# Toeplitz layer: the order of two VectorE steps, and sums that go straight to their table

## The edit

In VectorE's order low_of_rows now stands ahead of add_field. The tile `conv_acc`, the copy to the table once in a set, and the semaphore that guarded them are gone; `square` and `add_up` accumulate into columns of `sums` whose place is worked out from the loop's register.

```diff
@@ def toeplitz_layer
-        acc = sb("conv_acc", [P, 2, NIMG])
...
+        def sum_of(which, i, k):
+            return sums[:, which, k % B, bass.ds(i * SETS + k // B, 1)]
...
             def square(i, k):
                 sc.wait_ge(squared, reusable(n, 2))
-                sc.wait_ge(sums_kept, reusable(i * SETS + k // B, SETS))
                 nc.scalar.activation(junk[k % 2][:], ..., ACT.Square,
-                                     accum_out=acc[:, 1, k:k + 1]).then_inc(squared, 1)
+                                     accum_out=sum_of(1, i, k)).then_inc(squared, 1)
...
             def add_up(i, k):
                 ve.wait_ge(second, done(n))
-                ve.wait_ge(sums_kept, reusable(i * SETS + j, SETS))
                 ve.wait_ge(skipped, done(n))
                 nc.vector.scalar_tensor_tensor(out=xout[j][:, b], in0=ps_y[k % 2][:], ...,
-                                               op0=ALU.mult, op1=ALU.add, accum_out=acc[:, 0, k:k + 1])\
+                                               op0=ALU.mult, op1=ALU.add, accum_out=sum_of(0, i, k))\
                     .then_inc(x3_kept, 1)
-                if b == B - 1:
-                    ve.wait_ge(x3_kept, done(n))
-                    ve.wait_ge(squared, done(n))
-                    nc.vector.tensor_scalar(sums[:, :, :, bass.ds(i * SETS + j, 1)].rearrange("p s b o -> p s (b o)"),
-                                            acc[:, :, B * j:B * (j + 1)], 1.0, None, ALU.mult).then_inc(sums_kept, 1)
-            side_by_side(ve, TURNS, NIMG, [(3, add_field), (4, low_of_rows), (1, low_of_mid), (0, add_up)])
+            side_by_side(ve, TURNS, NIMG, [(4, low_of_rows), (3, add_field), (1, low_of_mid), (0, add_up)])
```

More of the change, by code:

```diff
@@ L1124, in toeplitz_layer @@
             sem(n) for n in ("channel_scalars", "rows_high_kept", "v_normed", "v_skipped", "u_high", "u_kept", "mid_high"))
-        rows_made, rows_kept, field_made, v_kept, first, mid_kept, second, x3_kept, squared, sums_kept = (
+        rows_made, rows_kept, field_made, v_kept, first, mid_kept, second, x3_kept, squared = (
             sem(n) for n in ("rows_made", "rows_kept", "field_made", "v_kept", "toeplitz1", "mid_kept",
-                             "toeplitz2", "x3_kept", "x3_squared", "x3_sums_kept"))
+                             "toeplitz2", "x3_kept", "x3_squared"))
         block = ctx.enter_context(nc.Block())
@@ L1317, in _ @@
         def _(ve):
-            start(ve, rows_kept, scalars_in, v_kept, mid_kept, x3_kept, sums_kept)
+            start(ve, rows_kept, scalars_in, v_kept, mid_kept, x3_kept)
             def low_of_rows(i, k):
```

## The computation

```python
# --- layers 0 and 1: spectral convolutions, both from few modes ---
x = x + _L0_conv_ref(_gn(x), ...)
x = x + _L1_conv_ref(_gn(x), ...)
# --- layer 2: k_f = outer product of two SSM kernels, one per axis ---
y_f = jnp.einsum('bhmn,chmn->bchmn', u_f, k_f)
y = irfftn(y_f)[..., :L1, :L2] + jnp.einsum('bhxy,ch->bchxy', u, D)
x = x + _L2_conv_ref(_gn(x), ...)
# --- layer 3: attention; needs mean and variance of x by group ---
x = x + _L3_conv_ref(_gn(x), ...)
```

## The kernel as it stood

| What | Before |
|---|---|
| time, median of 3 executions (lowest to highest) | 5607.93 us (5607.57 to 5610.07) |
| span of the profiled execution | 5604.7 us |
| busy in the span: PE, PE weight load, DVE, ACT, POOL | 90%, 67%, 67%, 56%, 48% |
| first to last start of L1361 (`add_up`) | 2041.0 to 4083.5 us |
| busy from 3000 to 3500 us: PE, DVE, ACT, POOL | 469.84, 382.10, 341.87, 395.06 us |
| granted TensorE clock from 3000 to 3500 us | 1.00 |

### Its profile

How to read it: one execution, slowest core, us unless ns; L and a number is a source line. 1 busy time by engine, 2 the same in 40 slices (tenths; PEclk the granted TensorE clock), 3 DMA queues, 4 the chain that set the end, 5 groups by cost and what they waited for, 6 DMA issues and landing times. The chain is left out here.

```text
span 5604.7 us, 123811 instructions
## 1 busy us (share of the span) xinstructions
PE 5037.8 (90%) x38056; PEld 3748.8 (67%) x38056; DVE 3736.8 (67%) x6939; ACT 3132.5 (56%) x5708; POOL 2709.0 (48%) x2842
## 2 busy tenths in 40 slices
PE   3799999989775759999999999999979999999999
PEld 3799999988775547777777777777754444444444
DVE  6334433334565957777777777777767777777777
ACT  1111111133455946666666666666646777777777
POOL 4000000011774047777777777777734444444444
PEclk9877877799998679999999999999989999999999
DMA  0545544375553145554554455455464555555555
GB/s 4 148 127 165 167 141 120 115 277 209 193 187 115 31 122 162 163 157 156 163 162 156 158 164 159 157 159 164 156 212 171 205 195 202 202 195 206 197 198 193
DMA packets 740807, 915.26 MB, mean 163 GB/s; under 512 B 45047, under 2 KB 686712, under 8 KB 703608
## 3 DMA queue, kind: packets, MB, share of 16 engines
q1 hardware_dynamic: 740732, 914.33, 49.2%
HBM read 636.05 MB, written 278.13 MB: 163 GB/s over the span
## 5 line engine op out<-in xcount | busy, mean ns | idle before, releaser
L1716 POOL TENSOR_TENSOR qz<-q,inv_den 128x512 f32<-128x512 f32 x512 | 651.0, 1272 | 697.9 <-ACT inv_den L1703 697.9
L1267 PE MATMUL y_ps<-toeplitz,mid 128*128 128x256 f16 x6144 | 758.9, 273 | 1.6 <-DVE mid L1350 1.6
L1255 PE MATMUL mid_ps<-toeplitz,u 128*128 128x256 f16 x6144 | 756.1, 273 | 0.3 <-POOL u L1207 0.2
L1207 POOL TENSOR_TENSOR u<-v_norm,u 128x512 f16<-128x512 f32 x512 | 593.4, 1159 | 302.1 <-ACT u L1296 291.9
L1192 POOL TENSOR_TENSOR v_norm<-v,channel_scalars 128x512 f32<-128x512 f32 x512 | 533.2, 1041 | 390.3 <-DVE v L1343 390.3
L1255 PEld LDWEIGHTS mid_ps<-toeplitz,u 128*128 128x128 f16 x6144 | 600.7, 98 | 126.6 <-POOL u L1207 0.5
L1267 PEld LDWEIGHTS y_ps<-toeplitz,mid 128*128 128x128 f16 x6144 | 561.1, 98 | 154.2 <-DVE mid L1350 81.0
L1311 ACT ACTIVATE conv_junk<-xout 128x512 f32<-128x512 f32 x512 | 323.4, 632 | 607.4 <-DVE xout L1361 607.4
L1325 DVE SCALAR_TENSOR_TENSOR rows<-rows_ps,rows 64x256 f16<-64x256 f32 x1024 | 430.7, 421 | 322.4 <-ACT rows L1284 315.4
L1729 DVE TENSOR_SCALAR q_relu<-q_ps,layer_biases 128x512 f32<-128x512 f32 x512 | 384.4, 751 | 306.2 <-ACT q_exp L1693 305.8
L430 ACT ACTIVATE half<-half_ps 128x512 f32 x256 | 152.9, 597 | 743.7 <-PE half_ps L406 743.7
(11 more groups left out here) (252 smaller groups left out, 9474.8 us busy)
## 6 DMA issues: line engine op xcount, KB each, us to landing
quad<-in_x SPq DMA_DIRECT2D x512, 256.0 KB, 3.8
xin<-in_x SPq DMA_DIRECT2D x512, 256.0 KB, 3.5
x<-xout SPq DMA_DIRECT2D x512, 256.0 KB, 2.3
att_in<-x SPq DMA_DIRECT2D x128, 1024.0 KB, 6.8
out<-att_out SPq DMA_DIRECT2D x128, 1024.0 KB, 4.8
w_row<-in_w SPq DMA_DIRECT2D x32, 2048.0 KB, 7.9
toeplitz<-kernel_parts SPq DMA_DIRECT2D x128, 384.0 KB, 3.4
sample_rows<-x SPq DMA_DIRECT2D x32, 1024.0 KB, 5.4
```

The costliest lines, as they stand in the source:

```text
L1207: nc.gpsimd.tensor_tensor(u[k % 2][:, 1], v_norm[k % 2][:], u[k % 2][:, 0], ALU.subtract).then_inc(u_kept, 1)
L1255: last = nc.tensor.matmul(ps_m[k % 2][:, m, :], u[k % 2][:, f, t, P * m:P * (m + 1)], matrix_rows(j, 0, g, t), start=t == 0 and (f, g) == ...
L1267: last = nc.tensor.matmul(ps_y[k % 2][:, m, :], mid[k % 2][:, f, t, P * m:P * (m + 1)], matrix_rows(j, 1, g, t), start=t == 0 and (f, g) = ...
L1716: nc.gpsimd.tensor_tensor(qz[k % 4][:], q[k % 4][:], inv_den[k % 2][:], ALU.mult).then_inc(scaled, 1)
```

## Forecast, written ahead of the run

A one-image ring of VectorE and ScalarE was taken to bound the kernel: 16.0 us a set before, 4 x 4.41 plus 0.26, 17.9 us, after; 1.9 us more for 128 sets, 245 us. Forecast 5860 us, range 5810 to 5925.

## Measured

Run time went up by 5.6%.

The changed kernel takes 5923.93 us (median of 4 executions, 5922.72 to 5925.56) against 5608.48 us for the kernel before on the same chip: 1.0563 times as long, 95% interval 1.0548 to 1.0578, or 315 us more. That lies inside the forecast range by 1 us only (its upper end is 5925 us), and 64 us above the forecast of 5860 us.

A forecast was written before the change was run, and what follows sets the result against it.

The forecast's parts named there:

- The ring: VectorE and ScalarE, feeding TensorE: add_up, square, rows, low rows, low middle; 3.74 us an image, 4.41 with add_field's 0.67.
- TensorE's slack: At TensorE, fed by VectorE and ScalarE: it has slack for 4.41 us an image.
- The register arithmetic: Working out the moving sum column: may add a little to each image; no size given.
- The ring of one image: VectorE and ScalarE: 3.74 us from one square to the next, plus 0.67, counted as 4 x 4.41 us a set.
- the set's scalars: Once a set, now on the ring: 0.26 us.
- The copy of the sums: VectorE, once a set: 0.35 us behind a 0.95 us wait, much of it hidden; its going saves some 0.4 us.
- The way to the other side: ScalarE's rows ready when add_up ends: nothing exposed, only the copy's 0.4 us times 128 left, 5555 us; faster 0.04.

## Review

### Why the prediction was right, and where it was short

**Main cause.** The change made the kernel 315 us slower because the swap put add_field (0.75 us, 0.67 us to the next start) on the closed chain that limits the layer: add_up, ScalarE's square, ScalarE's rows, VectorE's low rows, low_of_mid, the next add_up. The swap alone, with the sums kept and copied as before, cost 281 us. When ScalarE made the rows one image earlier and ahead of the square, and VectorE kept the new order, the kernel took 5401 us instead of 5924, and VectorE's wait for the rows from 2600 to 3400 us fell from 278.7 to 56.1 us. So it is not the new order as such that costs, but that order together with rows that stand behind the square.

**The ring, and TensorE's slack: right.** The prediction read a ring of 3.74 us from two successive squares and added 0.67 us. The changed kernel shows 4.49 us from add_up to add_up (3003.51 to 3008.00), which is 4.41 and the 0.09 us of the next point. VectorE idled 1.54 us ahead of its low rows there. That TensorE has slack held: its matmuls filled 84% of the layer (1978.79 of 2362 us), so it did not set the pace. The Trainium skill, page "Perfetto Trace Analysis", section "Tensor Engine Instruction (MATMUL, LD_WEIGHTS)", says that the queues of ScalarE, VectorE and GpSimd are strictly first in, first out. The trace agrees: the rows' high half starts when the square is over, at 3005.01, though its input does not depend on the square and ScalarE had idled 0.69 us ahead of the square.

**The register arithmetic: named, but left out of the sum.** The prediction said of the arithmetic that finds the place of a sum only that it "may add a little". Each square now starts 0.13 us after add_up's end instead of 0.04 us, since the sum's address is worked out on ScalarE in between, and the square is on the ring. With the sums written to fixed columns (all but the last turn's left out) the loss was 270 us instead of 315: 45 us, or 0.09 us for each of 512 images. The Trainium skill, page "Perfetto Trace Analysis", section "Sequencer Loop", says that the sequencer queues engine instructions and runs control instructions itself. The trace fits that: the arithmetic is recorded on ScalarE's sequencer as one step of 46 ns, starting at 3004.3, behind the end of add_up at 3004.25.

**The ring of one image was taken for all four: the other mis-sized term.** On every second image ScalarE's rows start about 0.12 us after the square's end (3008.96 + 0.63 = 3009.59, rows at 3009.71) and take 0.77 us instead of 0.75, and the low rows 0.87 instead of 0.85 us. The kernel before shows the same (square 3011.95 + 0.63 = 3012.58, rows at 3012.70). The 3.74 us came from an image without it. Put together: 4 x 4.41 + 4 x 0.09 for the addresses + 2 x 0.16 for these images + 0.22 for the set's scalars (3011.41 to 3011.63; the prediction had 0.26) = 18.54 us a set, against 17.90 in the prediction. Measured from the start of the first add_up (2043.4 us) to that of the last, 511 images later (4404.6 us), it is 4.62 us an image, 18.48 us a set. The 0.58 us a set that the sum lacked make some 74 us in 128 sets. The sum by itself gave 5853 us (5608 + 245, though 1.9 x 128 is 243), the forecast stood 7 us above that, and 5924 us were measured. So the mechanism was right, two terms of the ring were too small, and that the time lay just inside the range is partly luck.

**The copy of the sums: right that it was mostly hidden, but it cost more than was thought.** The prediction held that the copy delayed the kernel before by 0.4 us a set, as VectorE would have waited for the rows anyway. In one image of four it did not wait (150 waits in 200 images from 2600 to 3400 us): the copy, which waits for the set's last square, and add_field behind it kept VectorE until the rows were long ready (kernel before):

```profile
3000.20 0.75 ACT L1284 ACTIVATE rows<-rows_ps 64x256 f16<-64x256 f32 x2
...
3000.49 0.35 DVE L1368 TENSOR_SCALAR x_sums<-conv_acc 128x8 f32 x1 [0.95 <-ACT conv_junk L1311]
...
3001.16 0.75 DVE L1343 SCALAR_TENSOR_TENSOR v<-field_ps,channel_scalars,xin 128x512 f32<-128x512 f32 x1 [0.33 <-POOL v_skip L1192]
3001.83 0.84 DVE L1325 SCALAR_TENSOR_TENSOR rows<-rows_ps,rows 64x256 f16<-64x256 f32 x2
```

The low rows start 0.88 us after the rows' high half ends (3000.95), in the next set 0.46 us (3017.24 to 3017.70), and 0.03 us in the other images (3009.59 to 3009.62). By these two sets that is some 0.64 us a set, 82 us. The direct sums alone, in the old order, made the kernel 44 us faster, their address arithmetic (some 46 us) included, and VectorE then waited for the rows in all of 204 images. In the new order the copy itself is hidden: with the swap alone, copy and all, VectorE waited for the rows in every image, and the loss was 281 us; with the swap and fixed columns, without the copy, it was 270 us. These 11 us lie on ScalarE: with the copy kept, the first square of a set starts 0.12 us after add_up's end (3013.87 to 3013.99) instead of 0.04 us, which is 10 us in 128 sets. That this is the arithmetic for the copy's semaphore, for which the squares wait, is likely but not shown.

**The way to the other side did not come.** The prediction's case for a faster kernel, 5555 us, was that ScalarE's rows are ready when add_up ends. From 2600 to 3400 us VectorE waited for them 172 times in 173 images. The direct sums alone, in the old order, did take 5562 us, but the 5555 us counted no register arithmetic (some 46 us) and too little for the copy; the two errors have opposite signs, so that agreement is luck.

**Open.** Why every second image's rows start 0.12 us later. By the order of the steps it is the second image of a pair, whose modes lie in partitions 64 to 127. But the late start belongs to what stands behind the square, not to the rows. With the rows ahead of the square, keep_mid (L1306) stands behind it, and now every second keep_mid is late, while the rows start 0.03 us behind the step ahead of them (3001.06 to 3001.09):

```profile
3001.88 0.63 ACT L1313 ACTIVATE conv_junk<-xout 128x512 f32<-128x512 f32 x1
3002.42 0.18 ACT L1313 ACTIVATION_READ_ACCUMULATOR conv_junk<-xout  x1
3002.63 0.69 ACT L1306 ACTIVATE mid<-mid_ps,channel_scalars 128x512 f16<-128x512 f32 x1
...
3005.41 0.63 ACT L1313 ACTIVATE conv_junk<-xout 128x512 f32<-128x512 f32 x1
3005.95 0.19 ACT L1313 ACTIVATION_READ_ACCUMULATOR conv_junk<-xout  x1
3006.04 0.67 ACT L1306 ACTIVATE mid<-mid_ps,channel_scalars 128x512 f16<-128x512 f32 x1
```

The first keep_mid starts 0.12 us after the square's end (3002.51), behind the read of the square's sum; the second starts at the square's end (3006.04), before that read is over (3006.14). The profile names no releaser, and no run shows why the two differ.

### What to carry to other kernels

With engines that run their steps in a fixed order, follow the ring through the orders of two engines, not only through the data: a step that fills a wait is free where it stands and can cost its full length one place later. Before taking a ring's length from one pair of rows, check two or four turns, as images of one set can differ. Where an address is worked out from a loop register, look at whether the arithmetic stands behind the wait of an instruction on the ring; if so, every turn pays for it.

### What the runs showed that was not expected

Address arithmetic of 46 ns on ScalarE's sequencer delays a square by 0.09 us an image, 45 us in all, four times what the copy it replaced cost in the new order, its semaphore included (11 us). And one place in ScalarE's order decided over some 520 us (315 us slower than the kernel before, or 205 us faster): with the rows ahead of the square the same work took 5401 us, and TensorE's matmuls left no gap from 2600 to 3400 us, against 84% over the layer of the changed kernel (1978.79 of 2362 us).
